# A gated cross-attention and mixture-of-experts layer: one engine's loop written out, one multiply moved to another engine

## The chip, the core and the metric

The kernel runs on one NeuronCore of a Trainium2 chip. The core's engines run side by side, each through its own list of instructions, and wait for each other on semaphores: TensorE (PE in the profile; PEld is its weight load), VectorE (DVE), ScalarE (ACT), GpSimd (POOL) and SyncE (SP, which here issues only DMAs). The metric is the device time of one execution in microseconds. The kernel before took 877.82 us in the median of three runs (876.63 to 879.81).

## The reference, cut to what matters

There are 2048 tokens of width 512. Stage one, the context stage, gives each token to one of four "context" experts by its token id and adds a gated feed-forward product. Stage two gives each token to 8 of 32 experts by a router and adds the weighted sum of their outputs.

```python
# stage 1: W = ctx[e] is both the up, the gate and the down weight of expert e
n   = layernorm(x)
g,u = silu(n @ W.T), n @ W.T
x1  = x + tanh(g_xattn) * ((g * u) @ W)          # e = f(token id)
# stage 2
h      = layernorm(x1)
scores = softmax(h @ wg.T); weights, idx = top_k(scores, 8); weights /= sum(weights)
out    = x1 + tanh(g_ffn) * sum_k weights_k * (silu(h @ w1[e]) * (h @ v1[e])) @ w2[e]
```

## The kernel before, in words

The tokens are sorted by context expert into lists of 128 rows each, XT = 19 lists with room for padding. `x_from` [128, 23] holds for each list the input rows to fetch, `x_to` the output rows to write, `x_ok` a 1 where a place in the list is filled.

The context stage then takes one list per step t, software-pipelined: in step t each engine works on several lists at once. All engines run the same schedule through `x_rounds` (L289): the steps -4 to 5 are written out with fixed addresses, the steps 6 to 17 are two turns of a hardware loop over six steps (`Fori`), and the steps 18 to 23 are written out again. Inside the loop a column such as `x_from[:, t]` has an address that depends on a register (`dyn`).

In step t, in the order in which each engine works it off:

- GpSimd: the reciprocal root of the variances of lists t+2 and t-2, two small instructions (`ve` L388, `rs` L390); the gather of the rows of list t+4 (a copy of one index column into `from_i`, L396, a wait for that copy, the indirect DMA L398); the store of the result rows of list t-2 (a copy of the output column into `to_i`, L415, a wait, the indirect DMA L419); the store of the router row of list t-5 (indirect DMA L428, which uses the column that is still in `to_i`); the low half of the normalised input of list t+2 (`low1`, L404); the low half of the second normalisation of list t-3 (`low2`, L409).
- VectorE: the gate of list t-5 (`gate`, L972: mask times `x_ok` into `mm`, L976; exponentials times mask with their sum into `exm`, L979; reciprocal; the weights of the row, L985), the two normalisations (L1010, L1016), which wait for `rs`, the hidden product `gu` (L1023), the top-8 choice of list t-4 (`choose`, whose last instruction L970 writes `chosen`), the low half of `gu` (L1028), the statistics of list t+3, and, at the start of the next step, the residual sum `x1b` (L1000) and its statistics (L955, L957).
- ScalarE: the first halves and copies between PSUM and SBUF, tanh and square of the hidden values (L521, L528), last the exponential of the router's logits (`ex`, L554).
- TensorE: the up product of list t (L661), transposes of the hidden values (L704), of the next list's input (L654, which needs `low1`), of the second normalisation (L713), the router's logits (L720), the down product of list t-1 (L661 again).

After the stage, VectorE sums the masks `mm` and a sort stage follows, then the expert stage, which takes most of the time.

Of the kernel before, what the change touches and what calls it, by code (L numbers as in the profile page):

```python
# [25 lines left out]
P = 128  # L26
# [7 lines left out]
XT = T // P + XE - 1  # L34
# [48 lines left out]
def program(nc, x, itok, ctx4, g_x, g_f, wg, w1, v1, w2, out):  # L83
# [4 lines left out]
    with ExitStack() as ctx:  # L88
        def sb(name, shape, dt=F32):
            return ctx.enter_context(nc.sbuf_tensor(name, shape, dt))  # L90

        def sem(names):
            got = [ctx.enter_context(nc.semaphore(n)) for n in names.split()]
            return got if len(got) > 1 else got[0]
# [47 lines left out]
        cstage = sb("cstage", [P, 2, KD, D])  # L142
        CT = sb("CT", [P, XE, 2, KD, D], BF16)
        xg = sb("xg", [P, X_RING, D])
        from_i = sb("from_i", [P, X_RING], I32)
        to_i = sb("to_i", [P, X_RING], I32)
        st1 = sb("st1", [P, 6])
        mv = sb("mv", [P, 2, 2])
        ve = sb("ve", [P, 2])
# [102 lines left out]
        s_ct, s_chi, s_clo = sem("ctx_transposed ctx_high ctx_low")  # L252
        s_wgin, s_wgt, s_wgc = sem("wg_in wg_transposed wg_ready")
        s_xg = sem(" ".join(f"xrows{n}" for n in range(X_RING)))
        s_fromi, s_toi = sem("from_index to_index")
        s_st1, s_mv1, s_ve, s_rs, s_xn1, s_hi1, s_lo1 = sem("stats1 meanvar1 variance_eps rstd norm1 high1 low1")
        s_tx, s_txe, s_mm1, s_th, s_sq, s_gu = sem("xT_done xT_ready mm1_done tanh_done square_done hidden_done")
        s_ghi, s_glo, s_tg, s_tge, s_mm2 = sem("ghigh glow gT_done gT_ready mm2_done")
# [116 lines left out]
        @block.gpsimd  # L375
        def _(pool):
            pool.iota(iota_i[:, :], [[1, IOTA]], base=0, channel_multiplier=0).then_inc(s_iota, 1)
            pool.iota(part_i[:, :], [[1, 1]], base=0, channel_multiplier=1).then_inc(s_iota, 1)
            pool.iota(own_i[:, :], [[1, TP]], base=1, channel_multiplier=TP).then_inc(s_iota, 1)
            pool.memset(zero_row[:, :], 0).then_inc(s_zero, 1)  # L380
            def rstd(t):

                if in_x(t.plus(2)):
                    pool.wait_ge(s_mv1, t.plus(3).n)
                if in_x(t.plus(-2)):
                    pool.wait_ge(s_mv2, t.plus(-1).n)
                pool.sem_inc(s_passed, 1)
                pool.tensor_scalar(ve[:, :], mv[:, :, 1], EPS, None, ALU.add).then_inc(s_ve, 1)  # L388
                pool.wait_ge(s_ve, t.plus(3).n)
                pool.tensor_tensor(rs[:, :], ve[:, :], power[:, :], ALU.pow).then_inc(s_rs, 1)  # L390

            def gather_x(t):
                r = t.mod(X_RING)

                at_least(pool, s_x1, t.plus(1 - X_RING).n)
                pool.tensor_copy(from_i[:, r:r + 1], x_from[:, dyn(t.n, 1)]).then_inc(s_fromi, 1)  # L396
                hold(pool, s_fromi, t.plus(1).n)
                pool.indirect_dma_start(xg[:, r], None, xr, bass.IndirectOffsetOnAxis(ap=from_i[:, r:r + 1], axis=0))\  # L398
                    .then_inc(s_xg[r], 16)

            def low1(t):

                pool.wait_ge(s_hi1, t.plus(1).n)
                pool.tensor_tensor(xhl[:, t.mod(2), D:2 * D], xn1[:, :], xhl[:, t.mod(2), 0:D], ALU.subtract).then_inc(s_lo1, 1)  # L404

            def low2(t):

                pool.wait_ge(s_hi2, t.plus(1).n)
                pool.tensor_tensor(row[:, t.mod(X_RING), D:2 * D], xn2[:, t.mod(2)], row[:, t.mod(X_RING), 0:D], ALU.subtract)\  # L409
                    .then_inc(s_lo2, 1)  # L410

            def store_x1(t):

                r = t.mod(X_RING)
                pool.tensor_copy(to_i[:, r:r + 1], x_to[:, dyn(t.n, 1)]).then_inc(s_toi, 1)  # L415
                pool.wait_ge(s_toi, t.plus(1).n)
                at_least(pool, s_sx, t.n * 16)
                hold(pool, s_x1, t.plus(1).n)
                pool.indirect_dma_start(out, bass.IndirectOffsetOnAxis(ap=to_i[:, r:r + 1], axis=0), x1b[:, t.mod(2)], None)\  # L419
                    .then_inc(s_sx, 16)  # L420

            def store_row(t):

                r = t.mod(X_RING)
                pool.wait_ge(s_lo2, t.plus(1).n)
                at_least(pool, s_sr, t.n * 16)
                hold(pool, s_g, t.plus(1).n)
                pool.indirect_dma_start(table, bass.IndirectOffsetOnAxis(ap=to_i[:, r:r + 1], axis=0), row_w[:, t.mod(X_RING)], None)\  # L428
                    .then_inc(s_sr, 16)

            def step(t):
                if in_x(t.plus(2)) or in_x(t.plus(-2)):
                    rstd(t)
                if in_x(t.plus(4)):
                    gather_x(t.plus(4))
                if in_x(t.plus(-2)):
                    store_x1(t.plus(-2))
                if in_x(t.plus(-5)):
                    store_row(t.plus(-5))
                if in_x(t.plus(2)):  # L440
                    low1(t.plus(2))
                if in_x(t.plus(-3)):
                    low2(t.plus(-3))

            pool.wait_ge(s_xready, 1)

            pool.wait_ge(s_zeroed, 32)
            x_rounds(pool, step)

            pool.wait_ge(s_sr, 16 * XT)  # L450
            pool.wait_ge(s_sx, 16 * XT)
            for t in range(XT, X_PEEL + X_LOOP * X_RING + 4):
                pool.wait_ge(s_xg[t % X_RING], (t // X_RING + 1) * 16)

            pool.wait_ge(s_mready, 1)

            def gather_h(t):
                r = t.mod(4)

                at_least(pool, s_gw, t.plus(-3).n)  # L460
                hold(pool, s_gi, 1 if t.i is None and t.n < 4 else t.plus(-2).n)
                pool.indirect_dma_start(hrow_w[:, r], None, table, bass.IndirectOffsetOnAxis(ap=g_i[:, r:r + 1], axis=0))\  # L462
                    .then_inc(s_hrow[r], 16)

            def add_rows(t, wait):

                r = t.mod(4)
                for back in (3, 2, 1):
                    v = t.plus(-back)
                    if t.i is not None or v.n >= 4:  # L470
                        pool.wait_ge(s_add[v.mod(4)], (v.uses(4) + (1 if back == 3 else wait)) * 16)
                    elif v.n >= 0:
                        pool.wait_ge(s_add[v.n], 16)
                hold(pool, s_si, t.plus(1).n)
                pool.indirect_dma_start(out, bass.IndirectOffsetOnAxis(ap=s_i[:, r:r + 1], axis=0), ysb[:, r], None,  # L475
                                        compute_op=ALU.add).then_inc(s_add[r], 16)

            for t in range(4):
                gather_h(At(None, t))

            def m_step(t, word, k):
                gather_h(t.plus(4))
                if t.i is not None or t.n >= 3:
                    add_rows(t.plus(-3), field(word, k))

            end = m_rounds(pool, m_step, t_words[:, 3])
            word = pool.value_load(t_words[0:1, 3, dyn(end.i + end.c // 4, 1)], min_val=0, max_val=2 ** 30 - 1)
            for back in (3, 2, 1):
                add_rows(end.plus(-back), field(word, 3 - back))
            for r in range(4):  # L490
                hold(pool, s_add[r], end.plus(r).uses(4) * 16)

                hold(pool, s_hrow[r], end.plus(r + 4).uses(4) * 16)
# [3 lines left out]
        def _(act):  # L497
# [10 lines left out]
            def step(t):  # L508
# [41 lines left out]
                if in_x(w):  # L550

                    act.wait_ge(s_nt, w.plus(1).n)
                    at_least(act, s_exm, w.n)
                    act.activation(ex[:, :], logit[:, :], ACT.Exp, bias=ntop[:, 0:1]).then_inc(s_ex, 1)  # L554

            x_rounds(act, step)

# [271 lines left out]
        def _(dve):  # L829
# [129 lines left out]
            def choose(t):  # L959

                n = t.plus(1).n
                dve.wait_ge(s_lg, n)
                dve.tensor_copy(logit[:, :], pg[:, 0:E]).then_inc(s_lc, 1)
                hold(dve, s_lc, n)
                dve.max(top[:, :], logit[:, :]).then_inc(s_top, 1)
                dve.wait_ge(s_top, n)
                dve.tensor_scalar(ntop[:, :], top[:, 0:1], -1.0, None, ALU.mult).then_inc(s_nt, 1)
                dve.match_replace(left[:, :], top[:, :], logit[:, :], LOW).then_inc(s_left, 1)
                dve.wait_ge(s_left, n)
                dve.tensor_tensor(chosen[:, :], left[:, :], logit[:, :], ALU.not_equal).then_inc(s_ch, 1)  # L970

            def gate(t):  # L972

                n = t.plus(1).n
                dve.wait_ge(s_ch, n)
                dve.tensor_scalar(mm[:, :, dyn(t.n, 1)].rearrange("p e a -> p (e a)"), chosen[:, :],  # L976
                                  x_ok[:, dyn(t.n, 1)], None, ALU.mult).then_inc(s_mm, 1)
                dve.wait_ge(s_ex, n)
                dve.scalar_tensor_tensor(exm[:, :], ex[:, :], 1.0, chosen[:, :], ALU.mult, ALU.mult,  # L979
                                         accum_out=den[:, 0:1]).then_inc(s_exm, 1)  # L980
# [236 lines left out]
```

## Time and profile before

| | |
|---|---|
| median of the runs | 877.82 us |
| profiled execution, time and span | 876.29 us, 874.5 us |
| PE, DVE, ACT, POOL busy | 760.9, 601.7, 438.8, 540.6 us |
| context stage, first GpSimd fetch to the last router row's gate | about 15 to 217.5 us |
| sort stage | 217.5 to about 290 us |
| expert stage | to the end |

Busy time counts instructions with a duration; register, branch, semaphore and DMA-issuing work is not in it. An instruction that stands still on its engine for a resource is busy in this count. PEclk is TensorE's granted clock as a share of full speed. In a timeline row the first two numbers are start and duration in us, and the bracket at its end is the time that the engine sat idle before it, with what released it. In a row of stretches there follow, after the stretch, its length, the busy time of the five engines with their instruction counts, the granted clock, the DMA share and GB/s.

### The profile page before, as it was taken

The page shows a single profiled execution, that of the slowest core. Times are in us where ns is not written, and L with a number is a line of the kernel's source. Part 1 is how long each engine was busy: PE and PEld are TensorE (multiplying, and loading weights), DVE is VectorE, ACT ScalarE, POOL GpSimd, SP SyncE. Part 2 cuts the span into 40 slices and gives each one's busy share as a digit, 9 for nine tenths or more (in the row PEclk, how much of TensorE's full clock was granted, in tenths as well). Part 3 has the DMA queues.
Part 4 walks back from the last instruction along what each step waited for, and adds up shares of the span by engine and source line. Part 5 has one row for each costly group of instructions (what it writes and reads, how often), then busy time and mean ns, then how long its engine had stood idle before and what let it go on. Part 6 is the DMA issues. An engine that isn't in the chain of part 4 may idle for free.

```text
span 874.5 us, 25317 instructions
## 1 busy us (share of the span) xinstructions
PE 760.9 (87%) x5408; PEld 465.6 (53%) x5409; DVE 601.7 (69%) x2068; ACT 438.8 (50%) x1097; POOL 540.6 (62%) x495
## 2 busy tenths in 40 slices
PE   4698889885567788999999999999999999999991
PEld 4454545454223455555665666666666656656660
DVE  8568888887989555676666666667666766776650
ACT  3565465554595344454454544445455544544430
POOL 1567777777000438666766666766767667667762
PEclk9899899897555899999999999999999999999995
DMA  6612222222000768999999989999899899998883
GB/s 202 206 55 96 77 76 85 91 81 88 26 1 5 223 158 192 223 195 256 215 206 227 232 203 212 224 232 214 200 217 257 208 244 223 206 212 186 155 147 49
DMA packets 84708, 144.37 MB, mean 165 GB/s; under 512 B 8864, under 2 KB 41632, under 8 KB 84672
## 3 DMA queue, kind: packets, MB, share of 16 engines
q0 software_dynamic: 38272, 97.20, 52.2%
q1 hardware_dynamic: 46400, 46.76, 16.1%
q8 instruction: 14, 0.23, 0.1%
q14 instruction: 22, 0.18, 0.1%
HBM read 94.32 MB, written 49.61 MB: 165 GB/s over the span
## 4 chain that ended last, share of the span: by engine, by line
PE 49%; issue 5%; DMA 5%; ACT 2%; DVEq 1%; DVE 1%; ACTq 1%; POOLq 0%; POOL 0%
PE bank L661 26%; PE bank L770 6%; DMA out_rows<-cstage,s_i 3%; PE bank L801 3%; PE bank L802 3%; PE bank L806 3%; PE bank L805 3%; PE bank L803 3%; PE bank L791 2%; ACT wsp L562 2%; DMA xg<-table,g_i 1%; DVEq L320 0%; DVE wsp L1140 0%; DVE guT L1163 0%; ACTq L562 0%
## 5 line engine op out<-in xcount | busy, mean ns | idle before, releaser
L475 POOL DMA_INDIRECT out_rows<-cstage,s_i x148 | 240.1, 1622 | 137.1 <-ACT s_i L570 61.3
L661 PE MATMUL bank<-wsp,xT 128*128 x1776 | 314.1, 327 | 6.0 <-issue 5.8
L661 PEld LDWEIGHTS bank<-wsp,xT 128*128 128x128 f16 x1776 | 168.1, 98 | 103.8 <-issue 8.9
L462 POOL DMA_INDIRECT xg<-table,g_i x152 | 151.7, 998 | 115.4 <-DVE g_i L1133 59.5
L1174 DVE SCALAR_TENSOR_TENSOR th<-sil,gw,bank 128x192 f32<-128x192 f32 x148 | 61.0, 412 | 187.9 <-ACT sil L577 180.9
L577 ACT ACTIVATE sil<-bank 128x192 f32<-128x192 f32 x148 | 48.4, 327 | 162.2 <-PE bank L661 160.7
L1147 DVE COPY xT<-bank 128x1024 f16<-128x1024 f16 x150 | 102.4, 683 | 9.4 <-PE bank L770 9.4
L582 ACT ACTIVATE guhl<-th 128x192 bf16<-128x192 f32 x148 | 53.6, 362 | 109.8 <-DVE th L1174 108.6
L569 ACT ACTIVATE cstage<-bank 128x512 f32<-128x512 f32 x148 | 87.1, 589 | 33.9 <-PE bank L806 33.8
L770 PE MATMUL bank<-id_h,xg 128*128 128x128 f16 x1200 | 92.3, 220 | 13.5 <-DMA xg<-table,g_i 13.5
L1140 DVE TENSOR_TENSOR wsp<-wst,wsp (+1 forms) x160 | 99.0, 684 | 0.1
L770 PEld LDWEIGHTS bank<-id_h,xg 128*128 128x128 f16 x1200 | 79.8, 98 | 34.3 <-DMA xg<-table,g_i 9.4
L562 ACT ACTIVATE wsp<-wst (+1 forms) x160 | 92.5, 618 | 1.0
L801 PE MATMUL bank<-wsp,guT 128*128 x148 | 56.5, 381 | 10.1 <-DVE guT L1163 10.1
L661 PE MATMUL bank<-CT,guT 128*128 x228 | 59.9, 419 | 1.7 <-ACT guT L526 1.7
L805 PE MATMUL bank<-wsp,guT 128*128 x148 | 56.4, 381 | 0.0
L802 PE MATMUL bank<-wsp,guT 128*128 x148 | 56.4, 381 | 0.0
L806 PE MATMUL bank<-wsp,guT 128*128 x148 | 56.3, 381 | 0.0
L803 PE MATMUL bank<-wsp,guT 128*128 x148 | 56.3, 381 | 0.0
L791 PEld LDWEIGHTS bank<-id_b,guhl 128*128 128x128 bf16 x444 | 37.2, 98 | 34.7
L1163 DVE COPY guT<-bank 128x384 bf16<-128x384 bf16 x148 | 51.6, 349 | 5.7 <-PE bank L791 5.6
L661 PE MATMUL bank<-CT,xT 128*128 x228 | 52.3, 379 | 3.3 <-ACT xT L534 3.3
(230 smaller groups left out, 1110.8 us busy)
## 6 DMA issues: line engine op xcount, KB each, us to landing
wst<-in_L_ffn_w SPq DMA_DIRECT2D x32, 384.0 KB
wst<-in_L_ffn_v SPq DMA_DIRECT2D x32, 384.0 KB
wst<-in_L_ffn_w SPq DMA_DIRECT2D x32, 256.0 KB
wst<-in_L_ffn_w SPq DMA_DIRECT2D x64, 128.0 KB
cstage<-in_ctx SPq DMA_DIRECT2D x4, 1024.0 KB, 7.1
xg<-table,g_i POOLq DMA_INDIRECT x152, 4.8
out_rows<-cstage,s_i POOLq DMA_INDIRECT x148
xg<-in_x,from_i POOLq DMA_INDIRECT x22, 4.0
```

The costliest lines, as they stand in the source:

```text
L462: pool.indirect_dma_start(hrow_w[:, r], None, table, bass.IndirectOffsetOnAxis(ap=g_i[:, r:r + 1], axis=0))\
L475: pool.indirect_dma_start(out, bass.IndirectOffsetOnAxis(ap=s_i[:, r:r + 1], axis=0), ysb[:, r], None, compute_op=ALU.add).then_inc(s_add[ ...
L562: act.activation(wsp[:, dyn(e % SLOTS, 1), 0, at], wst[:, dyn(e % 2, 1), at], ACT.Copy).then_inc(s_whi, 1)
L569: act.activation(ysb[:, t.mod(4)], py[t.mod(2)][:, :], ACT.Copy).then_inc(s_y, 1)
L661: mm_ = pe.matmul(dst, lhs[:, (part * KD + k) * P:(part * KD + k + 1) * P], weights(w, k), start=first and k == 0 and (part, w) == (0, 0), ...
L770: last = pe.transpose(tp[b][:, c * P:(c + 1) * P], hrow[:, t.mod(4), c * P:(c + 1) * P], id_h[:, :])
L801: pe.matmul(py[b][:, :], a, w2_(P, 0, 0), start=True, stop=False)
L802: pe.matmul(py[b][:, :], a, w2_(P, 1, 0), start=False, stop=False)
L803: pe.matmul(py[b][:, :], lo, w2_(P, 0, 0), start=False, stop=False)
L805: pe.matmul(py[b][:, :], c, w2_(P, 0, 1), start=False, stop=False)
L1140: dve.tensor_tensor(wsp[:, dyn(e % SLOTS, 1), 1, at], wst[:, dyn(e % 2, 1), at], wsp[:, dyn(e % SLOTS, 1), 0, at], ALU.subtract).then_inc( ...
L1147: dve.tensor_copy(hT[:, b], tp[b]).then_inc(s_hte, 1)
```

## The change

GpSimd no longer runs its part of the context stage through `x_rounds`: its 28 steps are written out one after the other. With t known, `x_from[:, t]` and `x_to[:, t]` stand at fixed addresses, so the indirect DMAs read their index column in place, and the copies into `from_i` and `to_i` with the waits behind them, the two tiles and the two semaphores are gone. In the written-out steps 6 to 17 the flag `looped` keeps the same waits and the same extra gathers as the loop had. The other engines keep their loops. The product of the choice mask with `x_ok` leaves VectorE and becomes an activation of ScalarE behind the exponential of the same step; it waits for `chosen`, and VectorE's next `chosen` waits for it. At the end of the stage GpSimd's waits stand in another order.

```diff
@@ gpsimd
-            def rstd(t):
-                if in_x(t.plus(2)):
+            def rstd(t, looped):
+                if looped or in_x(t.plus(2)):
                     pool.wait_ge(s_mv1, t.plus(3).n)
...
                 at_least(pool, s_x1, t.plus(1 - X_RING).n)
-                pool.tensor_copy(from_i[:, r:r + 1], x_from[:, dyn(t.n, 1)]).then_inc(s_fromi, 1)
-                hold(pool, s_fromi, t.plus(1).n)
-                pool.indirect_dma_start(xg[:, r], None, xr, bass.IndirectOffsetOnAxis(ap=from_i[:, r:r + 1], axis=0))\
+                pool.indirect_dma_start(xg[:, r], None, xr, bass.IndirectOffsetOnAxis(ap=x_from[:, t.n:t.n + 1], axis=0))\
                     .then_inc(s_xg[r], 16)
...
             def store_x1(t):
-                r = t.mod(X_RING)
-                pool.tensor_copy(to_i[:, r:r + 1], x_to[:, dyn(t.n, 1)]).then_inc(s_toi, 1)
-                pool.wait_ge(s_toi, t.plus(1).n)
                 at_least(pool, s_sx, t.n * 16)
                 hold(pool, s_x1, t.plus(1).n)
-                pool.indirect_dma_start(out, bass.IndirectOffsetOnAxis(ap=to_i[:, r:r + 1], axis=0), x1b[:, t.mod(2)], None)\
+                pool.indirect_dma_start(out, bass.IndirectOffsetOnAxis(ap=x_to[:, t.n:t.n + 1], axis=0), x1b[:, t.mod(2)], None)\
                     .then_inc(s_sx, 16)
...
-            x_rounds(pool, step)
-
+            for t in range(-4, XT + 5):
+                step(At(None, t), X_PEEL <= t < X_PEEL + X_LOOP * X_RING)
+
+            for t in range(XT, X_PEEL + X_LOOP * X_RING + 4):
+                pool.wait_ge(s_xg[t % X_RING], (t // X_RING + 1) * 16)
             pool.wait_ge(s_sr, 16 * XT)
             pool.wait_ge(s_sx, 16 * XT)
-            for t in range(XT, X_PEEL + X_LOOP * X_RING + 4):
-                pool.wait_ge(s_xg[t % X_RING], (t // X_RING + 1) * 16)
@@ scalar, end of a step
                     act.activation(ex[:, :], logit[:, :], ACT.Exp, bias=ntop[:, 0:1]).then_inc(s_ex, 1)
+
+                    act.wait_ge(s_ch, w.plus(1).n)
+                    act.activation(mm[:, :, dyn(w.n, 1)].rearrange("p e a -> p (e a)"), chosen[:, :], ACT.Copy,
+                                   scale=x_ok[:, dyn(w.n, 1)]).then_inc(s_mm, 1)
@@ vector, choose and gate
                 dve.wait_ge(s_left, n)
+                at_least(dve, s_mm, t.n)
                 dve.tensor_tensor(chosen[:, :], left[:, :], logit[:, :], ALU.not_equal).then_inc(s_ch, 1)
...
                 dve.wait_ge(s_ch, n)
-                dve.tensor_scalar(mm[:, :, dyn(t.n, 1)].rearrange("p e a -> p (e a)"), chosen[:, :],
-                                  x_ok[:, dyn(t.n, 1)], None, ALU.mult).then_inc(s_mm, 1)
                 dve.wait_ge(s_ex, n)
```

## Rows read from the trace of the kernel before

**Rows 1.** The page: busy time, share of the span and instructions of each engine.
```profile
PE 760.9 (87%) x5408; PEld 465.6 (53%) x5409; DVE 601.7 (69%) x2068; ACT 438.8 (50%) x1097; POOL 540.6 (62%) x495
```

**Rows 2.** Stretches, mostly from one `rs` of GpSimd (L390) to the next.
```profile
33.54:39.52 5.98, 4.25 (x26) 2.18 (x25) 2.71 (x5) 3.06 (x5) 3.33 (x6) 1.00 0.88 253
...
53.99:61.77 7.78, 7.51 (x59) 4.45 (x57) 4.72 (x9) 5.78 (x10) 5.94 (x8) 1.00 0.22 70
...
70.30:80.10 9.80, 7.50 (x54) 4.50 (x54) 8.21 (x21) 5.75 (x10) 7.66 (x9) 1.00 0.25 83
...
98.83:108.67 9.84, 9.84 (x50) 5.36 (x50) 7.15 (x21) 3.56 (x8) 7.63 (x9) 0.70 0.23 82
...
118.53:128.37 9.84, 7.50 (x54) 4.49 (x54) 8.82 (x21) 5.50 (x10) 7.63 (x9) 1.00 0.25 85
...
196.37:202.23 5.86, 4.24 (x33) 2.73 (x31) 5.00 (x18) 2.85 (x6) 4.58 (x6) 1.00 0.24 92
202.23:207.80 5.57, 3.48 (x23) 2.22 (x21) 4.72 (x16) 1.73 (x4) 4.30 (x7) 0.95 0.26 97
...
217.50:300.00 82.50, 53.23 (x251) 26.17 (x251) 66.98 (x285) 50.79 (x165) 9.34 (x9) 0.55 0.15 48
```

**Rows 3.** Timeline of GpSimd, one whole step of the loop.
```profile
118.18 0.26 POOL L388 TENSOR_SCALAR ve<-mv 128x2 f32<-128x2 f32 x1
118.53 0.73 POOL L390 TENSOR_TENSOR rs<-ve,power 128x2 f32<-128x2 f32 x1
119.22 0.18 POOL L396 COPY from_i<-x_from 128x1 int32 x1
120.26 1.60 POOL L398 DMA_INDIRECT xg<-in_x,from_i  x1 [0.86 <-POOL from_i L396]
121.87 0.68 POOL L415 COPY to_i<-x_to 128x1 int32 x1
123.48 1.00 POOL L419 DMA_INDIRECT out_rows<-x1b,to_i  x1 [0.93 <-POOL to_i L415]
124.79 0.97 POOL L428 DMA_INDIRECT table<-row_w,to_i  x1 [0.30 <-issue]
125.79 1.16 POOL L404 TENSOR_TENSOR xhl<-xn,xhl 128x512 f16<-128x512 f32 x1
126.90 1.16 POOL L409 TENSOR_TENSOR row_w<-xn,row_w 128x512 f16<-128x512 f32 x1
```

**Rows 4.** Timeline of GpSimd and VectorE in two steps of the loop.
```profile
120.21 0.68 DVE L1023 SCALAR_TENSOR_TENSOR gu<-th,sq 128x512 f32<-128x512 f32 x1
121.83 0.68 DVE L1028 TENSOR_TENSOR guhl<-gu,guhl 128x512 bf16<-128x512 f32 x1
...
139.98 1.10 POOL L398 DMA_INDIRECT xg<-in_x,from_i  x1 [0.88 <-POOL from_i L396]
140.00 0.70 DVE L1023 SCALAR_TENSOR_TENSOR gu<-th,sq 128x512 f32<-128x512 f32 x1
```

**Rows 5.** Timeline of VectorE and GpSimd, steps in the loop and at the stage's end.
```profile
125.19 2.93 DVE L976 TENSOR_SCALAR mm<-chosen,x_ok 128x32 f32 x1
...
215.44 1.17 POOL L409 TENSOR_TENSOR row_w<-xn,row_w 128x512 f16<-128x512 f32 x1
215.44 1.23 DVE L970 TENSOR_TENSOR chosen<-left,logit 128x32 f32<-128x32 f32 x1
```

**Rows 6.** Waits from 61.77 to 196.03: us in total, times, longest.
```profile
ACT th L521 <- PE bank L661: 32.2, 14, 4.8
...
PE bank L654 <- POOL xhl L404: 18.7, 11, 2.4
```

**Rows 7.** Timeline of TensorE, one step of the loop.
```profile
127.00 0.62 PE L654 MATMUL bank<-id_h,xhl 128*128 128x128 f16 x8 [2.34 <-POOL xhl L404]
...
128.74 4.42 PE L661 MATMUL bank<-CT,guT 128*128 x12
```

**Rows 8.** Groups by line, 61.77 to 196.03: busy us, mean ns.
```profile
L554 ACT ACTIVATE ex<-logit,ntop 128x32 f32<-128x32 f32 x14 | 4.4, 312 | 0.0
```

More of the change, by code:

```diff
@@ L144, in program @@
         xg = sb("xg", [P, X_RING, D])
-        from_i = sb("from_i", [P, X_RING], I32)
-        to_i = sb("to_i", [P, X_RING], I32)
         st1 = sb("st1", [P, 6])
@@ L254, in program @@
         s_xg = sem(" ".join(f"xrows{n}" for n in range(X_RING)))
-        s_fromi, s_toi = sem("from_index to_index")
         s_st1, s_mv1, s_ve, s_rs, s_xn1, s_hi1, s_lo1 = sem("stats1 meanvar1 variance_eps rstd norm1 high1 low1")
@@ L412, in store_x1 @@
             def store_x1(t):
-                r = t.mod(X_RING)
-                pool.tensor_copy(to_i[:, r:r + 1], x_to[:, dyn(t.n, 1)]).then_inc(s_toi, 1)
-                pool.wait_ge(s_toi, t.plus(1).n)
                 at_least(pool, s_sx, t.n * 16)
                 hold(pool, s_x1, t.plus(1).n)
-                pool.indirect_dma_start(out, bass.IndirectOffsetOnAxis(ap=to_i[:, r:r + 1], axis=0), x1b[:, t.mod(2)], None)\
+                pool.indirect_dma_start(out, bass.IndirectOffsetOnAxis(ap=x_to[:, t.n:t.n + 1], axis=0), x1b[:, t.mod(2)], None)\
                     .then_inc(s_sx, 16)
             def store_row(t):
-                r = t.mod(X_RING)
                 pool.wait_ge(s_lo2, t.plus(1).n)
@@ L427, in store_row, with step @@
                 hold(pool, s_g, t.plus(1).n)
-                pool.indirect_dma_start(table, bass.IndirectOffsetOnAxis(ap=to_i[:, r:r + 1], axis=0), row_w[:, t.mod(X_RING)], None)\
+                pool.indirect_dma_start(table, bass.IndirectOffsetOnAxis(ap=x_to[:, t.n:t.n + 1], axis=0), row_w[:, t.mod(X_RING)], None)\
                     .then_inc(s_sr, 16)
[L431 to L434, printed above, removed]
+            def step(t, looped):
+                if looped or in_x(t.plus(2)) or in_x(t.plus(-2)):
+                    rstd(t, looped)
+                if looped or in_x(t.plus(4)):
                     gather_x(t.plus(4))
@@ L439, in step @@
                     store_row(t.plus(-5))
-                if in_x(t.plus(2)):
+                if looped or in_x(t.plus(2)):
                     low1(t.plus(2))
```

## The prediction

> **What bounds the kernel now.** The page names TensorE, 87% busy [rows 1], but that is mostly the expert stage, which the change leaves alone. So I read the context stage by itself, cut into stretches from one `rs` of GpSimd to the next. In the middle of the stage such a step takes 9.84 us, and in it TensorE is busy for 7.50 us, VectorE for 8.82, ScalarE for 5.50, GpSimd for 7.63 [rows 2]. No engine looks full. The timeline of GpSimd settles it [rows 3]: its instructions follow each other without a pause that another engine ends. All that stands between them are 0.86 us after the copy into `from_i`, 0.93 us after the copy into `to_i`, and 0.30 us ahead of the second of two DMAs that follow each other. From the start of `ve` at 118.18 to that of `low2` at 126.90 are 8.72 us, and `low2` with the way to the next `ve` fills the remaining 1.12. GpSimd is the bound: busy or issuing for the whole of the step.
>
> The others wait for it. TensorE loses up to 2.4 us a step in front of the transposes of the next input (L654), which need `low1`, 18.7 us in all [rows 6]. VectorE's 8.82 us contain 2.93 us of `mm`, a 32-column multiply [rows 5]: it started at 125.19 and ended when GpSimd's `low2` did, at 128.06 [rows 3]. The same happened to `chosen` at the stage's end: 1.23 us beside a `low2` that began with it [rows 5]. So a small VectorE instruction stands still while GpSimd runs a two-tensor operation, and VectorE's own work is only 8.82 - 2.93 = 5.9 us.
>
> This holds from 70.30, when the row stores have begun, to 196.37: 126.07 us for 13 steps, 9.70 each (the starts of its first and last stretch) [rows 2]. Before, GpSimd has slack: 3.33 us busy of 5.98 in an early step, and in the stretch from 53.99 TensorE is busy for 7.51 of 7.78 [rows 2].
>
> **The change part by part.**
>
> *The copies.* Per step the copy into `from_i` with the pause behind it goes, 119.22 to 120.26, 1.04 us; and that into `to_i`, 121.87 to 123.48, 1.61 us [rows 3]. Together 2.65 us, all of it on the path.
>
> *What comes in their place.* The gather now follows `rs` and the store of `x1b` follows the gather. No row shows an indirect DMA right behind a computation whose result it doesn't need. Bounds: 0.03 us, which is what computation behind a DMA costs (124.79 + 0.97 to 125.79), and 0.86 us, the pause behind a copy that is waited for; the nearest row is the 0.30 us of a DMA whose waits have passed while another instruction runs [rows 3]. I take 0.30 for each of the two: 0.60 us.
>
> *The lengths of the DMAs.* The gather took 1.60 us when VectorE's `gu` (two SBUF inputs) had begun 0.05 us ahead of it, and 1.10 us when `gu` began 0.02 us behind it [rows 3, 4]. So it loses 0.50 us if it meets such an operation at its start, and once begun it neither waits nor makes `gu` wait (0.70 against 0.68 us). The copy into `to_i` lost as much, 0.68 against 0.18 us, to the subtraction of L1028 [rows 3, 4]. After the change the gather begins 0.3 us behind `rs`, when VectorE is still in its first normalisation: 1.10 us. Counted from the end of `rs`, `gu` came at 0.95 us and L1028 at 2.57 to 3.25 us in the step shown (119.26 to 120.21, 121.83 and 122.51) [rows 3, 4]. The gather then lies at 0.3 to 1.4, the store of `x1b` at 1.7 to 2.7, the row store at 3.0: the last meets L1028. Between 0 and 0.5 us for that, I take 0.4.
>
> The Trainium skill, "SBUF — State Buffer", section "SBUF: two separate sides", has VectorE and GpSimd share one port pair under an exclusive lock, which whoever starts first holds for its whole instruction, against a VectorE operation with two SBUF inputs too. The trace agrees for `low2` (1.23 us of `chosen`) and disagrees for the DMA, beside which `gu` ran its 0.70 us; by the rule for DMAs as well the sum would be that of the second rival below.
>
> *The step.* 9.84 - 2.65 + 0.60 - 0.50 + 0.40 = 7.69, say 7.7 us on GpSimd. What is late next: TensorE needs 7.50 us [rows 2], hardly less. VectorE's 5.9 us and `ve` with `rs` (118.18 to 119.26, 1.08 us), even strictly one after the other, make 7.0. ScalarE has 5.50 us and the new multiply.
>
> *The multiply on ScalarE.* Nearest row: the exponential of the same 32 columns, 0.31 us [rows 8]; the strided output and the two register addresses may bring it to twice that. Queued behind it are the first half of list t-2's row and the tanh of the next list. ScalarE waits for TensorE ahead of that tanh for 32.2 us in 14 steps, 2.3 each [rows 6], and the same slack in a step of 7.7 us is still 7.7 - 5.8 = 1.9: it costs nothing. Without that cover it costs 0.3 to 0.6 us a step. The wait for `chosen` is new, but in the code `chosen` lies only two small instructions behind the `ntop` that starts the exponential. On VectorE the multiply gives nothing: its stall ended before `rs` did, and `exm`, with two SBUF inputs, will stand still in its place. The wait of `chosen` for the previous step's `mm` has passed long before.
>
> *The stage's ends.* In the two steps from 53.99 to 70.30 (16.31 us) TensorE bounds at about 7.7: 0.9 us. In the two behind 196.37 (5.86 and 5.57 us [rows 2]) a copy with its pause goes, 1.04, and 0.30 comes; 1.5 us in all, of which I take 1.0, since VectorE's way from `rs` to the next statistics is about as long. The stall of `chosen` at 215.44 may go, 0 to 1.0, taken as 0.3. The waits in another order at the end cost nothing: GpSimd works 9.34 of the 82.5 us that follow [rows 2]; uncovered they would cost one DMA's landing.
>
> *Sum.* 126.07 - 13 x 7.7 = 26.0, and 0.9 + 1.0 + 0.3 make 28.2 us. The profiled execution took 876.3 us, a span of 874.5 and 1.8 around it: 848.1. The median of the runs is 1.5 us above that execution, so I predict 849.5.
>
> **The rivals.**
>
> 1. *TensorE becomes the bound.* If the new pauses are nearer 0.03 us and nothing blocks, GpSimd needs 7.0 us and TensorE's 7.50 decide: 28.6 us from the 13 steps, some 3 from the ends, 846. For it: GpSimd passes from `low1` to `low2` without a pause. Against: each DMA behind a DMA shows 0.30.
>
> 2. *The pauses and the port give it back.* The gather keeps its 0.86 us pause and its 1.60, and a store loses 0.5: 9.84 - 2.65 + 0.86 + 0.30 + 0.50 = 8.85 us. 11.0 us from the 13 steps and 1.5 from the ends: 865; half way, at 8.3 us, 857. For it: in the loop now, the gather and the `to_i` copy both meet VectorE in the step shown. Against: the gather moves away from `gu`. The lock of the skill's page would come out here.
>
> 3. *The clock.* In four of the 13 steps TensorE's clock fell, one stands in the rows at 0.70 with TensorE busy for all 9.84 us [rows 2]. It fell behind a 2.34 us wait for `low1` (127.00), and the product behind it took 4.42 us [rows 7]. Now the slack hides that; in a step of 7.7 us each such fall would cost 9.84 - 7.7 = 2.1, 8.5 in all: 858. Against: the waits that came ahead of the falls shrink to some tenths, and the steps from 33.54 on, with little waiting, ran at full clock.
>
> 4. *Slower: GpSimd's longer list of instructions must be fetched.* The loop's six steps ran twice from one copy; now all 28 stand in a row. If fetching stops GpSimd in each written-out step, it decides from 2.0 us a step (9.70 - 7.7) on; at 3 us the kernel takes 890. Against: the steps behind 196.37 are already written out, and in 5.86 us GpSimd shows none but the known pauses.
>
> 5. *No change*: another chain holds the step at 9.7 us; 875. Nothing in the rows shows one.
>
> **How the numbers follow.** Forecast 0.55, rivals 0.15, 0.18, 0.07, 0.03 and 0.02. The range from 842 to 862 us takes in forecast, first and third rival and the nearer half of the second, and leaves out about 0.14. About 0.3% (2.6 us) can be told from no change. Faster 0.95, the same 0.02, slower 0.03.
>
> **What would show it.** GpSimd's timeline between two `rs`: about 7.7 us; a pause of 0.3 ahead of the gather, which lasts 1.1; one store of 1.4. TensorE's wait ahead of L654 under 0.5 us and its clock at 1.00 through the stage. VectorE's stall on `exm`. A stage that ends near 189 us and later stages of the same length. The prediction is wrong if the gather starts 0.86 us behind `rs`, if the clock still falls, or if ScalarE reaches its tanh late.

## The result, and the profile after

The changed kernel took 847.51 us in the median of four runs (846.81 to 850.1) against 878.82 for the kernel before on the same chips: a ratio of 0.9665, 95% interval 0.964 to 0.9689. The prediction was 849.5. The profiled execution took 846.99 us with a span of 845.2, 29.3 us less than before.

First the page's busy times, which answer to [rows 1]:

```profile
PE 747.0 (88%) x5315; PEld 462.2 (55%) x5409; DVE 573.9 (68%) x2049; ACT 441.5 (52%) x1116; POOL 527.0 (62%) x454
```

VectorE has lost 27.8 us of "busy" time, most of it time in which it stood still. Next the stretches, cut at the reciprocal roots as in [rows 2]; the first row holds the 13 steps that took 126.07 us before, the second the end of the stage up to VectorE's sum of the masks, the third the expert stage from its first gather on, the others are single steps:

```profile
68.66:166.15 97.49, 96.37 (x670) 59.32 (x681) 81.61 (x247) 72.45 (x132) 85.03 (x91) 1.00 0.31 108
166.15:186.17 20.02, 13.01 (x76) 9.74 (x76) 16.16 (x63) 9.41 (x21) 15.11 (x16) 0.79 0.25 96
250.67:845.20 594.53, 545.04 (x4087) 341.68 (x4160) 370.75 (x1351) 275.70 (x747) 392.34 (x300) 0.97 0.89 203
...
98.81:106.34 7.53, 7.48 (x55) 4.63 (x55) 6.06 (x19) 5.70 (x11) 6.55 (x7) 1.00 0.31 110
113.77:121.53 7.76, 7.65 (x55) 4.82 (x57) 6.09 (x19) 5.76 (x12) 6.55 (x8) 1.00 0.31 106
136.46:143.89 7.43, 7.38 (x53) 4.50 (x53) 6.37 (x19) 5.51 (x11) 6.52 (x8) 1.00 0.35 108
```

13 steps in 97.49 us, 7.50 each, most of them 7.42 or 7.43. TensorE is busy for all but 0.05 us of such a step, at full clock throughout these 13. The same two stretches of the kernel before:

```profile
70.30:196.37 126.07, 107.90 (x677) 63.34 (x677) 107.97 (x261) 70.75 (x118) 97.24 (x118) 0.92 0.24 83
196.37:217.50 21.13, 12.30 (x74) 9.26 (x71) 16.68 (x69) 8.56 (x18) 15.12 (x19) 0.76 0.24 91
```

In the stage's last 20 us the clock is below full speed in both kernels, 0.76 before and 0.79 after. GpSimd's timeline of one step answers to [rows 3]:

```profile
136.15 0.23 POOL L385 TENSOR_SCALAR ve<-mv 128x2 f32<-128x2 f32 x1
136.46 0.72 POOL L387 TENSOR_TENSOR rs<-ve,power 128x2 f32<-128x2 f32 x1
137.38 1.35 POOL L393 DMA_INDIRECT xg<-in_x,x_from  x1 [0.19 <-issue]
139.03 0.99 POOL L411 DMA_INDIRECT out_rows<-x1b,x_to  x1 [0.30 <-issue]
140.33 0.97 POOL L419 DMA_INDIRECT table<-row_w,x_to  x1 [0.30 <-issue]
141.34 1.17 POOL L399 TENSOR_TENSOR xhl<-xn,xhl 128x512 f16<-128x512 f32 x1
142.45 1.16 POOL L404 TENSOR_TENSOR row_w<-xn,row_w 128x512 f16<-128x512 f32 x1
143.58 0.22 POOL L385 TENSOR_SCALAR ve<-mv 128x2 f32<-128x2 f32 x1
```

Still without a pause that another engine ends: 7.43 us from `ve` to `ve`. In only two of the 13 steps does GpSimd wait ahead of `ve`, for 0.28 and 0.30 us. The copies are gone; 0.19 us stand ahead of the gather, 0.30 ahead of each store. The waits from 61.49 to 166.15 answer to [rows 6]; TensorE's wait for `low1` has gone from 18.7 us to 0.3, and ScalarE still has 1.4 us a step ahead of its tanh:

```profile
ACT th L513 <- PE bank L657: 19.4, 14, 2.0
...
PE bank L650 <- POOL xhl L399: 0.3, 1, 0.3
```

Last, from the timeline, the multiply in its new place, and the product `exm` on VectorE, which takes over the stall, as far as there is one (before: [rows 5]):

```profile
132.70 0.34 ACT L549 ACTIVATE mm<-chosen,x_ok 128x32 f32 x1
...
135.65 0.59 DVE L974 SCALAR_TENSOR_TENSOR exm<-ex,chosen 128x32 f32<-128x32 f32 x1
```

So the 29.3 us add up: the 13 steps give 126.07 - 97.49 = 28.6; what lies ahead of them gives 70.30 - 68.66 = 1.6; the end of the stage up to the sum of the masks takes 20.02 instead of 21.13 us (196.37 to 217.50), 1.1. That is 31.3. The sort stage is as long as before, and the expert stage took 2.0 us more (592.54 before, by the same cut). Over the ten profiled executions of this study the expert stage took 592.5 to 596.8 us, whichever kernel ran, so those 2 us are no effect of the change that could be told from that spread.

### The profile page after: what moved, and what is told of

It reads as the page before. It is cut to its first block, busy times and chain, and to the rows that moved or that the text cites. A ratio compares the mean times of both kernels' runs of the same rounds, so it can differ in the third digit from the quotient of the medians.

```text
span 845.2 us, 25125 instructions
## 1 busy us (share of the span) xinstructions
PE 747.0 (88%) x5315; PEld 462.2 (55%) x5409; DVE 573.9 (68%) x2049; ACT 441.5 (52%) x1116; POOL 527.0 (62%) x454
## 4 chain that ended last, share of the span: by engine, by line
PE 50%; issue 6%; DMA 4%; ACT 2%; DVE 1%; DVEq 1%; ACTq 1%; POOL 1%; POOLq 0%
PE bank L657 27%; PE bank L766 6%; PE bank L798 4%; DMA out_rows<-cstage,s_i 3%; PE bank L802 3%; PE bank L799 3%; PE bank L801 3%; PE bank L787 2%; PE bank L797 2%; ACT wsp L558 2%; DMA xg<-table,g_i 1%; POOL out_rows L467 1%; DVEq L317 1%; DVE wsp L1135 0%; DVE guT L1158 0%
## 5 line engine op out<-in xcount | busy, mean ns | idle before, releaser
L798 PE MATMUL bank<-wsp,guT 128*128 x148 | 56.3, 381 | 6.2 <-DVE guT L1158 1.8
L799 PE MATMUL bank<-wsp,guT 128*128 x148 | 56.3, 381 | 0.0
L801 PE MATMUL bank<-wsp,guT 128*128 x148 | 56.3, 381 | 0.0
L802 PE MATMUL bank<-wsp,guT 128*128 x148 | 56.3, 381 | 0.0
L657 PE MATMUL bank<-CT,guT 128*128 x216 | 51.7, 379 | 2.3 <-ACT guT L518 1.7
L600 ACT ACTIVATE CT<-iota_h,m_lo 128x128 f16<-128x128 f16 x152 | 44.6, 385 | 10.7 <-DVE m_lo L1051 8.8
```

The source lines that it names most:

```text
L657: mm_ = pe.matmul(dst, lhs[:, (part * KD + k) * P:(part * KD + k + 1) * P], weights(w, k), start=first and k == 0 and (part, w) == (0, 0), ...
L798: pe.matmul(py[b][:, :], a, w2_(P, 1, 0), start=False, stop=False)
L799: pe.matmul(py[b][:, :], lo, w2_(P, 0, 0), start=False, stop=False)
L801: pe.matmul(py[b][:, :], c, w2_(P, 0, 1), start=False, stop=False)
L802: pe.matmul(py[b][:, :], c, w2_(P, 1, 1), start=False, stop=True).then_inc(s_md, 1)
```

## The experiments

The theory: GpSimd's instruction stream alone held the step, so the copies with the pauses behind them are the whole gain; writing the loop out only makes their removal possible; the multiply's place does nothing. The first four kernels take the change apart.

**The GpSimd part alone.** The multiply is back on VectorE.

```diff
+                dve.tensor_scalar(mm[:, :, dyn(t.n, 1)].rearrange("p e a -> p (e a)"), chosen[:, :],
+                                  x_ok[:, dyn(t.n, 1)], None, ALU.mult).then_inc(s_mm, 1)
...
-                    act.wait_ge(s_ch, w.plus(1).n)
-                    act.activation(mm[:, :, dyn(w.n, 1)].rearrange("p e a -> p (e a)"), chosen[:, :], ACT.Copy,
-                                   scale=x_ok[:, dyn(w.n, 1)]).then_inc(s_mm, 1)
```

> The change without its ScalarE part: GpSimd written out and reading its index columns in place, the mask multiply back on VectorE. My theory: GpSimd's removed copies carry the whole gain and the multiply's stall ended before the reciprocal root did, so 847 to 849 us, the step between two roots 7.4 to 7.5 us, the multiply standing still for about 0.5 us and the product behind it back at 0.18. Rival: with the step now short, VectorE's extra instruction (0.16 us) lies on the path: a step of 7.6 us and 849.5 to 851.

848.25 us, ratio to before 0.9676 (0.9639 to 0.9713), which holds the whole change's ratio. Its stretch of 13 steps and two rows of its timeline:

```profile
67.66:165.43 97.77, 96.58 (x671) 59.45 (x682) 83.17 (x260) 69.73 (x119) 85.33 (x91) 1.00 0.31 108
```
```profile
134.82 0.54 DVE L969 TENSOR_SCALAR mm<-chosen,x_ok 128x32 f32 x1
...
135.27 0.18 DVE L972 SCALAR_TENSOR_TENSOR exm<-ex,chosen 128x32 f32<-128x32 f32 x1
```

97.77 against 97.49 us: the multiply's move is worth 0.3 us of 13 steps at most. The stall is where it was before, only shorter.

**The multiply alone.** The kernel before, with the activation on ScalarE.

```diff
-                dve.tensor_scalar(mm[:, :, dyn(t.n, 1)].rearrange("p e a -> p (e a)"), chosen[:, :],
...
+                    act.activation(mm[:, :, dyn(w.n, 1)].rearrange("p e a -> p (e a)"), chosen[:, :], ACT.Copy,
+                                   scale=x_ok[:, dyn(w.n, 1)]).then_inc(s_mm, 1)
```

> The kernel before with only the mask multiply moved to ScalarE; GpSimd keeps its loop and its copies. My theory: no difference, 876 to 880 us, the step stays at 9.85 us and the 2.9 us stall passes from the multiply to the product of exponentials and mask. Rival: the stall on VectorE was part of what made the step long, and taking the multiply away gives back up to its 2.9 us in 13 steps: 840 to 865.

877.61 us, ratio 1.0002 (0.9977 to 1.0027). The 13 steps took 124.79 us, 1.3 less than before, which is no difference in the time. Most of the 1.3 us is one more short step: three took 8.8 to 8.9 us instead of two. In its timeline the product stands still as long as the multiply did:

```profile
152.75 0.97 POOL L428 DMA_INDIRECT table<-row_w,to_i  x1 [0.30 <-issue]
...
153.09 2.98 DVE L982 SCALAR_TENSOR_TENSOR exm<-ex,chosen 128x32 f32<-128x32 f32 x1
...
153.74 1.17 POOL L404 TENSOR_TENSOR xhl<-xn,xhl 128x512 f16<-128x512 f32 x1
154.85 1.16 POOL L409 TENSOR_TENSOR row_w<-xn,row_w 128x512 f16<-128x512 f32 x1
```

That 2.9 us stall on VectorE looked like the largest waste of the step, and nothing that bounds the time depended on it. The Trainium skill, "SBUF — State Buffer", section "SBUF: two separate sides", lets a VectorE operation with two SBUF inputs wait for the whole of a GpSimd instruction that reads SBUF, if that one started first. The trace agrees in part: `exm` ended with `low2`, but it had begun 0.65 us ahead of `low1`, beside a row store, and stood through both low halves. `gu`, which began 0.02 us behind a DMA, ran its 0.70 us beside it [rows 4]; whether the rule takes in the instruction that issues a DMA, no run shows. So the prediction's reading, that a small VectorE instruction stands still while GpSimd runs a two-tensor operation, leaves the stall's first 0.6 us unexplained.

**The loop written out, the copies kept.**

```diff
+                pool.tensor_copy(from_i[:, r:r + 1], x_from[:, t.n:t.n + 1]).then_inc(s_fromi, 1)
+                hold(pool, s_fromi, t.plus(1).n)
+                pool.indirect_dma_start(xg[:, r], None, xr, bass.IndirectOffsetOnAxis(ap=from_i[:, r:r + 1], axis=0))\
...
+                pool.tensor_copy(to_i[:, r:r + 1], x_to[:, t.n:t.n + 1]).then_inc(s_toi, 1)
+                pool.wait_ge(s_toi, t.plus(1).n)
```

> The change with the copies into from_i and to_i and the waits behind them put back, at fixed addresses: GpSimd's steps are written out, the multiply is on ScalarE. My theory: writing the loop out is worth nothing by itself, since the copies and the pauses behind them fill the same 2.65 us as before: 876 to 880 us, a step of 9.7 to 9.85. Rival: the register addresses and the loop's branches cost time in each step; then 0.3 us or more a step goes, 874 us or less, and if they were the larger part, under 862.

876.88 us, ratio 0.9999 (0.9978 to 1.0019). The 13 steps, and GpSimd around the copies:

```profile
71.60:195.47 123.87, 107.84 (x662) 64.73 (x676) 102.58 (x247) 72.67 (x131) 96.12 (x117) 0.90 0.25 85
```
```profile
129.97 1.61 POOL L398 DMA_INDIRECT xg<-in_x,from_i  x1 [0.86 <-POOL from_i L396]
131.58 0.70 POOL L415 COPY to_i<-x_to 128x1 int32<-128x1 int32 x1
133.13 1.00 POOL L419 DMA_INDIRECT out_rows<-x1b,to_i  x1 [0.84 <-POOL to_i L415]
```

The pause behind `from_i` is the same 0.86 us at a fixed address; behind `to_i` it is 0.84 instead of 0.93. The step is 9.53 us, 0.17 less than before, of which the multiply's move alone shows 0.10 (124.79 us in 13 steps). So the register addresses and the loop cost some 0.1 us a step, which the time doesn't resolve, and the rival's 0.3 us or more is excluded. The clock fell here too, 0.90 in the mean.

**One copy back.** The gather reads in place, the copy into `to_i` with its wait stays.

```diff
+                r = t.mod(X_RING)
+                pool.tensor_copy(to_i[:, r:r + 1], x_to[:, t.n:t.n + 1]).then_inc(s_toi, 1)
+                pool.wait_ge(s_toi, t.plus(1).n)
```

> The change with only the copy into to_i and its wait put back, the gather reads its column in place. My theory: GpSimd's step grows by that copy (0.18 to 0.68 us) and its 0.93 us pause less the 0.30 us that stand there now, 0.8 to 1.3 us, and TensorE has nothing to hide it: a step of 8.2 to 8.8 us, 858 to 866 us. Rival: TensorE alone sets the step after the change and GpSimd has room: under 852 us.

862.17 us, ratio 0.9808 (0.9773 to 0.9843).

```profile
67.72:177.81 110.09, 98.55 (x671) 59.67 (x684) 94.50 (x247) 74.94 (x133) 91.05 (x104) 1.00 0.28 96
```
```profile
135.74 1.36 POOL L395 DMA_INDIRECT xg<-in_x,x_from  x1 [0.19 <-issue]
137.11 0.20 POOL L412 COPY to_i<-x_to 128x1 int32<-128x1 int32 x1
138.16 1.53 POOL L416 DMA_INDIRECT out_rows<-x1b,to_i  x1 [0.84 <-POOL to_i L412]
```

8.47 us a step, 0.97 above the changed kernel. In the step shown the store lost 0.5 us as well; in others it took 1.0. The steps take 8.7 us where the store is long, seven of the 13, and 8.2 elsewhere. The long ones are those where VectorE's subtraction (L1028) began 0.03 to 0.05 us ahead of the store; where it began 0.03 us ahead or less, or behind it, the store took 1.0. All of it comes through: nothing hides a copy on GpSimd here.

The other four ask what holds the step at 7.42 us now, since TensorE shows hardly a pause either.

**Less GpSimd work.** `low2` on 64 of 512 columns, so that the rest of that low half is zero; a memset of the whole tile ahead of the stage sees to that.

```diff
+            pool.memset(row_w[:, :, :], 0)
...
-                pool.tensor_tensor(row[:, t.mod(X_RING), D:2 * D], xn2[:, t.mod(2)], row[:, t.mod(X_RING), 0:D], ALU.subtract)\
+                pool.tensor_tensor(row[:, t.mod(X_RING), D:D + 64], xn2[:, t.mod(2), 0:64], row[:, t.mod(X_RING), 0:64], ALU.subtract)\
```

> The changed kernel with GpSimd's low2 on 64 of its 512 columns (the rest of the low half of the second normalisation is zero), which takes some 0.8 us from GpSimd's step. My theory: after the change TensorE's gapless work is within 0.1 us of GpSimd's, so the step only falls from 7.42 to about 7.35 us and the time by 1 us or less, 845.5 to 848. Rival: GpSimd alone sets the step; then it falls to 6.6 us and the time to about 836.

845.57 us, ratio 0.9613 (0.9582 to 0.9644). The memset took 2.81 us of GpSimd, and the first reciprocal root came at 24.56 us instead of 22.16 in the changed kernel.

**More GpSimd work.**

```diff
+                if looped or in_x(t.plus(2)) or in_x(t.plus(-2)):
+                    pool.tensor_scalar(spent[:, :], idle[:, :], 1.0, None, ALU.add)
```

> The changed kernel with one more small GpSimd instruction in each step, behind the reciprocal root: 64 columns plus a constant into a tile that nobody reads, some 0.2 to 0.3 us. My theory: GpSimd has no room, so the step grows by that length to 7.6 to 7.8 us and the time by 3 to 6 us, 850 to 854. Rival: TensorE alone sets the step and GpSimd has room: 7.42 us and 847 to 848.

850.82 us, ratio 0.9689 (0.9652 to 0.9726).

**Less TensorE work.** Four of the twelve products of the down projection are left out.

```diff
-                    three(py[0][:, :], guT, ctx_, True, True).then_inc(s_mm2, 1)
+                    for k in range(KD):
+                        for w_ in (0, 1):
+                            last = pe.matmul(py[0][:, :], guT[:, k * P:(k + 1) * P], ctx_(w_, k),
```

> The changed kernel with four of the twelve products of the context stage's down projection left out (the low half of the hidden values), 0.87 us of TensorE's step. My theory: GpSimd's back-to-back instructions hold the step at 7.42 us, TensorE's saving turns into a wait ahead of the transposes of the next input, and the time stays at 846 to 848.5. Rival: TensorE alone sets the step: 6.6 us and about 836.

846.99 us, ratio 0.9624 (0.9589 to 0.9659).

**Both cuts.** The two diffs of less GpSimd and less TensorE work together, with the memset.

> Both cuts at once: low2 on 64 of 512 columns and four of the twelve products of the down projection left out. My theory: GpSimd and TensorE are bounds together, so only this one shortens the step, down to the next bound, VectorE's way from one reciprocal root to the next: 5.96 us to the second variance and 1.05 us for the two root instructions, 7.0 to 7.1 us, 841 to 844. Rival: one of the two alone was the bound, and this run equals the better of the two single cuts.

847.88 us, ratio 0.9651 (0.9619 to 0.9684). The intervals of the three cuts overlap, so the traces decide. The 13 steps, of less and of more GpSimd work, of less TensorE work, and of both cuts:

```profile
72.65:168.04 95.39, 94.66 (x663) 58.54 (x675) 77.95 (x248) 71.11 (x131) 74.16 (x91) 1.00 0.32 110
```
```profile
68.73:169.67 100.94, 97.68 (x671) 59.56 (x684) 83.93 (x248) 72.85 (x133) 89.28 (x105) 1.00 0.30 104
```
```profile
67.81:165.21 97.40, 85.85 (x607) 53.22 (x618) 81.50 (x247) 72.86 (x131) 84.93 (x91) 1.00 0.31 108
```
```profile
71.20:166.59 95.39, 85.56 (x606) 53.12 (x617) 77.94 (x248) 72.48 (x131) 74.22 (x92) 1.00 0.32 111
```

With less TensorE work the steps take 97.40 us against 97.49: GpSimd holds them, and TensorE's saving turns into a wait for `low1` (us in total, times, longest):

```profile
PE bank L650 <- POOL xhl L399: 10.9, 12, 1.4
```

With more GpSimd work they take 100.94, 0.27 us a step more in the mean, although the added instruction took 0.60, two to three times what I had expected of it: the gather behind it began later and took 1.10 instead of 1.35, and its 0.19 us pause went.

```profile
131.72 0.60 POOL L429 TENSOR_SCALAR spent<-idle 128x64 f32<-128x64 f32 x1
132.28 1.10 POOL L396 DMA_INDIRECT xg<-in_x,x_from  x1
```

GpSimd has no room. With less GpSimd work they take 95.39, 7.34 each, so 0.8 us less on GpSimd brings 0.16. The times of the two kernels with less GpSimd work don't show these 2.1 us, since the memset puts the first root 2.4 us later in both. So the expected 845.5 to 848 us of the first came out partly by that.

I had named TensorE as what holds it there, and the runs show that it doesn't. With less GpSimd work and all of TensorE's, steps as short as 7.18 us are seen:

```profile
94.92:102.10 7.18, 7.13 (x52) 4.35 (x52) 5.96 (x20) 5.32 (x11) 5.67 (x7) 1.00 0.33 112
```

The kernel with both cuts has the same 95.39 us, with 9 us less TensorE work. The expectation of 7.0 to 7.1 us for it missed. What decides in both is VectorE's way from one root to the next, as GpSimd's waits for the second variance and VectorE's steps show (both cuts):

```profile
131.16 0.55 DVE L1010 TENSOR_SCALAR xn<-xg,mv,rs 128x512 f32<-128x512 f32 x1 [0.48 <-POOL rs L388]
...
136.90 0.18 DVE L958 BATCH_NORM_AGGREGATE mv<-st 128x2 f32<-128x6 f32 x1 [0.15 <-DVE st L956]
...
137.27 0.22 POOL L386 TENSOR_SCALAR ve<-mv 128x2 f32<-128x2 f32 x1 [0.58 <-issue]
...
137.58 0.72 POOL L388 TENSOR_TENSOR rs<-ve,power 128x2 f32<-128x2 f32 x1
...
138.34 0.55 DVE L1010 TENSOR_SCALAR xn<-xg,mv,rs 128x512 f32<-128x512 f32 x1 [0.49 <-POOL rs L388]
```

From 131.16 to 138.34 are 7.18 us, one step; I had left out the 0.19 us from the variance (137.08) to `ve`. In both kernels three of the 13 steps are 0.35 to 0.6 us longer, the same three, two of them where VectorE's own loop begins a turn. In the changed kernel the same steps take 7.5 to 7.8 us. In them VectorE stands idle for 0.51, 0.31 and 0.52 us ahead of its residual sum; the first of them, in the changed kernel:

```profile
74.14 0.75 DVE L995 SCALAR_TENSOR_TENSOR x1b<-bank,gate_x,xg 128x512 f32<-128x512 f32 x1 [0.51 <-DMA out_rows<-x1b,x_to]
```

The profile names a store of result rows here, but in the run with one copy back it puts gaps of 0.51, 0.31 and 0.52 us in the same place down to nothing, so why VectorE is late stays open. After the change two limits stand within 0.25 us: GpSimd's 7.42 and VectorE's 7.18. TensorE's busy time of 7.37 is not a third, since the same work went into 7.18; what TensorE needs at least is not shown.

## Why the prediction was right, and where its terms were off

- *What bounds the kernel before: GpSimd, with its copies on the path.* Shown: with the copies back at fixed addresses the time is that of before, with one back it lies between, with the multiply alone nothing moves.
- *The copies, 2.65 us.* Gone as forecast. *In their place, 0.60 us:* 0.19 + 0.30 = 0.49. The gather's pause is below the row that I took and far from the 0.86 us end.
- *The gather at 1.10 us:* a miss, it took 1.35 in most steps. *The row store at 1.4:* a miss the other way, it took 0.97. The longer gather had moved it to 140.33, when VectorE's subtraction of the low half (139.77 to 140.45) was nearly over; in the two steps with a gather of 1.09 us it began earlier in that subtraction and took 1.31 and 1.30. The two nearly cancel: -0.11 + 0.25 - 0.40 = -0.26, and 7.69 - 0.26 = 7.43, the measured step.
- *The step, 7.7 us.* 7.50 in the mean: the forecast was 2.6 us long over 13 steps. *The ends, 2.2 us:* 2.7. TensorE was to hold the two steps ahead of the 13 at about 7.7 us; they took 7.48 and 7.17. The sum came to 28.2 against 31.3 up to the sum of the masks; the expert stage's spread took 2.0 of the difference back. The median lay 0.5 us above the profiled execution, not 1.5. That 849.5 lies within 2 us of 847.5 is partly luck.
- *What is late next:* TensorE was named, with 7.50 us, and this step failed. That was its busy time in the longer steps, not the least that its work takes: the same work went into 7.18 us, and a third less of the down projection changed nothing. VectorE's path comes next; it was put at 7.0 and is 7.18.
- *The multiply:* nothing, as forecast, and the stall did pass to `exm`. It shrank from 2.9 us to 0.5, because VectorE now reaches it only when `low2` is half done (135.65, with `low2` from 135.03 to 136.19). ScalarE's slack ahead of its tanh is 1.4 us a step, where 1.9 was forecast, and enough.
- *The rivals.* TensorE as the bound: its 846 us lies as near to 847.5 as the forecast does, so the time doesn't tell the two apart. The run with less TensorE work does: its 13 steps take 97.40 us, against 97.49. The clock: it stayed at 1.00 in all 13 steps, while before and with the copies kept it fell to 0.92 and 0.90 in the mean; the forecast of 1.00 through the stage missed at its end, where it was 0.79. With one copy back TensorE waited 0.7 to 1.2 us a step, and the clock stayed at 1.00 as well. Fetching: GpSimd's written-out steps show no pause of that kind. The port: the gather kept half of its 0.50 us loss, and in the changed kernel two of the row stores lost 0.3.

## What to carry to other kernels

Read a software-pipelined stage one period at a time, and look for the engine whose instructions follow each other without a pause that another engine ends; its busy share may be far from full (7.63 of 9.84 us here), because the pauses ahead of its DMAs are not counted. A one-column copy is cheap by its duration (0.18 us) and dear by the wait behind it (0.86 us): what counts is the wait of an instruction for its own engine ahead of a DMA. And a long stall on an engine that waits for the same event anyway, like the 2.9 us multiply, is worth nothing that the time shows. Nor does a busy time close to the step make a bound: TensorE was busy for 7.37 of 7.42 us, and taking work from it gave nothing.

## What the runs showed that I had not expected

An indirect DMA whose operands need no wait starts 0.19 us behind a computation on GpSimd, less than behind another DMA (0.30). The gather's length depends on tenths: from the timeline of the changed kernel, it took 1.09 us where it began 0.06 us behind VectorE's first normalisation, and 1.35 where it began 0.16 us behind it, though that instruction has one wide SBUF input. In the run with more GpSimd work it began 0.6 us behind it, and took 1.10.

```profile
122.38 0.55 DVE L1005 TENSOR_SCALAR xn<-xg,mv,rs 128x512 f32<-128x512 f32 x1 [0.48 <-POOL rs L387]
...
122.44 1.09 POOL L393 DMA_INDIRECT xg<-in_x,x_from  x1 [0.19 <-issue]
...
137.22 0.55 DVE L1005 TENSOR_SCALAR xn<-xg,mv,rs 128x512 f32<-128x512 f32 x1 [0.32 <-POOL rs L387]
```

What of the normalisation delays it was not tried and stays open.
